# Layer 1 of a four-layer graph network: aggregate first, as a turned float32 product, then the weight

### Which function is being tuned?

```python
# x: (128 graphs, 64 nodes, 512 features), adj: (128, 64, 64), float32
x = layernorm(x + L0(x, adj))          # three hops with attention-like transition weights
# --- layer 1, where the change acts: three graph convolutions ---
def gcn(x, adj, W, b):
    support = einsum('bnf,fh->bnh', x, W)          # rows times weight
    return einsum('bnm,bmh->bnh', adj, support) + b  # then adjacency
y = relu(gcn(x, adj, W1, b1))
y = relu(gcn(y, adj, W2, b2))
x = layernorm(x + gcn(y, adj, W3, b3))
# --- layer 2: attention over 64 nodes; layer 3: per-node gate from (q . adj k) ---
x = layernorm(x + L2(x, adj))
x = layernorm(x + L3(x, adj))
```

### Which lines change?

Since adj (x W) = (adj x) W, layer 1 multiplies by the adjacency first. With the rows as stationary and the turned adjacency as moving operand, one float32 product gives (adj x) already turned (`turned`), so the transposes and the separate aggregate go. The product is split into `featT` and multiplied by the weight into `support_ps`; the bias is added in that PSUM bank by VectorE, and ScalarE's relu writes float32 rows to one of four `hidden_x` buffers. `adjT` is plain float32, one copy, loaded by two DMAs straight into its diagonal blocks, where it was loaded whole and split by ScalarE and VectorE. In layer 3, keys times adjacency is one float32 product where it was two float32r ones. PSUM banks are dealt out anew, `featT` indices of layers 2 and 3 shift by two (`late`), and the first two turns of layer 2 come after slots 19 and 20.

```diff
-        adjT = sb("adjT", [P, PAIRS, 2, P], F32R)
+        adjT = sb("adjT", [P, PAIRS, P])
+        more_x = sb("more_x", [P, 2, D])
+        hidden_x = [t[:, i] for t in (row_scratch, more_x) for i in range(2)]
-        support_ps, feat_ps, setup_ps = [bank[1], bank[7]], [bank[6], bank[0], bank[2], bank[4]], [bank[3], bank[5]]
+        turned_ps, support_ps, setup_ps = bank[0:2], bank[6:8], [bank[3], bank[5]]
...
-            sp.dma_start(adj_turned_raw[:], adj_turned).then_inc(s["adjT_loaded"], 16)
+            sp.wait_ge(s["pool_const"], 3)
+            for g in HALVES:
+                sp.dma_start(adjT[g, :, g], adj_turned[g]).then_inc(s["adjT_loaded"], 16)
... # TensorE
-            def turn1(q): ...            # turn(feat_ps[q % IN_FLIGHT], xs[:, q, :])
-            def turn_hidden(k): ...      # turn(feat_ps[...], row_scratch[:, k % 2, :])
-            def aggregate(k): ...        # mix(feat_ps[q % IN_FLIGHT], adjT[:, q], nodes[k % 3])
+            def turned(k):
+                x = xs[:, slot_pair(k), :] if slot_step(k) == 0 else hidden_x[k % IN_FLIGHT]
+                if slot_step(k) == 0:
+                    pe.wait_ge(s_norm[0], slot_pair(k) + 1)
+                else:
+                    pe.wait_ge(s["relu"], hidden_count(k - IN_FLIGHT))
+                if k < 2:
+                    pe.wait_ge(s["adjT_loaded"], 16 * 2)
+                    for part in ("edge_i", "y2_hi", "y2_lo"):
+                        pe.wait_ge(s[part], PAIRS)
+                else:
+                    pe.wait_ge(s["z_lo"], k - 1)
+                for c in range(C):
+                    cols = slice(c * P, (c + 1) * P)
+                    last = mm(turned_ps[k % 2][:, cols], x[:, cols], adjT[:, slot_pair(k), :], start=True, stop=True)
+                last.then_inc(s["z_mm"], 1)
+
+            def support(k):
+                pe.wait_ge(s["z_hi"], k + 1)
+                pe.wait_ge(s["z_lo"], k + 1)
+                if k < 2:
+                    pe.wait_ge(s[("edge_sum", "trans0T_lo")[k]], PAIRS)
+                else:
+                    pe.wait_ge(*support_read(k - 2))
+                if slot_pair(k) == 0:
+                    wait_split(pe, (GCN1, GCN2, GCN3)[slot_step(k)])
+                rows_times(support_ps[k % 2], k % 2, (w_gcn1, w_gcn2, w_gcn3)[slot_step(k)]).then_inc(s["support_mm"], 1)
... # TensorE, the steady order
-            for k in range(2, SLOTS):
-                support(k)
-                if slot_step(k - 2) < GCN_STEPS - 1:
-                    turn_hidden(k - 2)
-                elif turned_after(k) is not None:
-                    turn1(turned_after(k))
-                if k == SLOTS - 2:
-                    turn2(0)
-                    turn2(1)
-                aggregate(k - 1)
+            for k in range(2, SLOTS - 1):
+                turned(k + 1)
+                support(k)
                 for group in setup_after.get(k, ()):
                     setup(group)
+                if k in TURN2_SLOTS:
+                    turn2(TURN2_SLOTS.index(k))
             query(0, 0)
-            aggregate(SLOTS - 1)
+            support(SLOTS - 1)
... # TensorE, layer 3
-                mm(dst, adjT[:, p, H, :], k3[:, p % 2], start=True, stop=False)
-                mm(dst[:, 0, :], adjT[:, p, L, :], k3[:, p % 2, H], start=False, stop=True).then_inc(s["nbr3_mm"], 1)
+                mm(nbr3_ps(p), adjT[:, p, :], qk3[:, p % 2, 1], start=True, stop=True).then_inc(s["nbr3_mm"], 1)
... # ScalarE
+            def turned_high(k):
+                wait(act, s["support_mm"], k - 1)
+                high(feat(k % 2, H), chunks(turned_ps[k % 2]), s["z_mm"], k + 1, s["z_hi"])
-            def node_high(k): ...
-            def hidden_high(k): ...
+            def hidden_relu(k):
+                act.wait_ge(s["hidden"], hidden_count(k))
+                nc.scalar.activation(hidden_x[k % IN_FLIGHT], support_ps[k % 2], ACT.Relu).then_inc(s["relu"], 1)
+            for k in range(2, SLOTS - 1):
+                if slot_step(k - 1) < GCN_STEPS - 1:
+                    hidden_relu(k - 1)
+                turned_high(k + 1)
+                if k - 1 in TURN2_SLOTS:
+                    x2T_high(TURN2_SLOTS.index(k - 1))
... # VectorE
+            def turned_low(k):
+                low(feat(k % 2, L), chunks(turned_ps[k % 2]), feat(k % 2, H), s["z_hi"], k + 1, s["z_lo"])
-            def node_low(k): ...
-            def hidden_low(k): ...
             def hidden(k):
-                dve.wait_ge(s["gcn_mm"], k + 1)
-                ve.tensor_tensor(row_scratch[:, k % 2, :], feat_ps[slot_pair(k) % IN_FLIGHT], bias_gcn[slot_step(k)][:],
-                                 ALU.add).then_inc(s["hidden"], 1)
+                dve.wait_ge(s["support_mm"], k + 1)
+                ve.tensor_tensor(support_ps[k % 2], support_ps[k % 2], bias_gcn[slot_step(k)][:], ALU.add) \
+                    .then_inc(s["hidden"], 1)
```

More of the change, by code:

```diff
@@ L113, in build @@
         blocksT = [sb(f"blocksT{i}", [P, 2, P], F32R) for i in range(2)]
-        prod3 = sb("prod3", [P, 2, 2, N])
-        q3 = sb("q3", [P, 2, E3])
-        k3 = sb("k3", [P, 2, 2, E3], F32R)
+        prod3 = sb("prod3", [P, 2, N])
+        qk3 = sb("qk3", [P, 2, 2, E3])
         cols = sb("cols", [P, 640])
@@ L162, in y2_sources @@
             return tuple((ps[:, 0:LEAD], slice(cols.start, cols.start + LEAD)) for ps, cols in second_y2_parts)
-        support_ps, feat_ps, setup_ps = [bank[1], bank[7]], [bank[6], bank[0], bank[2], bank[4]], [bank[3], bank[5]]
-        q2_ps, scores_ps, mix_ps, value_ps = [bank[1], bank[7]], bank[5:7], [bank[0], bank[4]], [bank[2], bank[4]]
-        x3T_ps, weight3_ps, value3_ps, rest3_ps = bank[3], bank[5:7], [bank[0], bank[4]], [bank[1], bank[7], bank[2]]
+        turned_ps, support_ps, setup_ps = bank[0:2], bank[6:8], [bank[3], bank[5]]
+        q2_ps, scores_ps, mix_ps, value_ps = [bank[2], bank[6]], [bank[5], bank[7]], [bank[0], bank[4]], [bank[1], bank[4]]
+        x3T_ps, weight3_ps, value3_ps, rest3_ps = bank[3], [bank[5], bank[7]], [bank[0], bank[4]], [bank[2], bank[6], bank[1]]
         FIRST3 = (D + 2 * E3) // 2
@@ L173, in x2T_ps, with late @@
             return bank[5] if p == 1 else bank[3]
+        def late(p):
+            return p + 2
         def scores_of(p):
@@ L183, in nbr3_ps @@
         def nbr3_ps(p):
-            return weight3_ps[p % 2][:, 0:P].rearrange("p (a n) -> p a n", a=2)
+            return weight3_ps[p % 2][:, 0:E3]
         def w3_bc_ps(p):
@@ L203, in build @@
             alpha0 den0 inv0 trans0 trans0T_mm trans0T_hi trans0T_lo hop1_mm y1_hi y1_lo hop_mm hop_bias
-            adjT_loaded adjT_hi adjT_lo
-            turn1_mm x1_bias feat_hi feat_lo support_mm node_hi node_lo gcn_mm hidden turn_hidden_mm
+            adjT_loaded
+            x1_bias z_mm z_hi z_lo support_mm hidden relu
             x2T_mm x2T_hi x2T_lo x2_bias q2T_mm q2T_hi q2T_lo value_mm value_hi value_lo row_sum2 rowbias2 scores_mm
             scores2 exp2 attn2 inv2 probs2 probsT_mm probsT_hi probsT_lo mix_mm
-            x3T_mm x3T_hi x3T_lo rest3_mm q3 k3_hi k3_lo nbr3_mm w3 diag3 w3_bc_mm value3_mm
+            x3T_mm x3T_hi x3T_lo rest3_mm qk3 nbr3_mm w3 diag3 w3_bc_mm value3_mm
             neg3 exp3_all exp3 inv3 gate3 norm_rest
@@ L250, in build @@
         M_SLOT, V3_SLOT, V2_SLOT = 16, 18, 20
+        TURN2_SLOTS = (SLOTS - 5, SLOTS - 4)
         setup_after = {M_SLOT - 2: (ROW_WEIGHTS,), M_SLOT - 1: (CONST2,),
@@ L274, in hidden_count, with support_read @@
             return k // GROUP_SLOTS * (GROUP_SLOTS - IN_FLIGHT) + k % GROUP_SLOTS + 1
-        def turned_after(k):
-            return slot_pair(k + 2) if k + 2 < SLOTS and slot_step(k + 2) == 0 else None
+        def support_read(k):
+            if slot_step(k) == GCN_STEPS - 1:
+                return s_sum[1], slot_pair(k) + 1
+            return s["relu"], hidden_count(k)
         block = ctx.enter_context(nc.Block())
@@ L365, in _ @@
                 nc.gpsimd.memset(b[:], 0.0)
-            nc.gpsimd.memset(adjT[:].bitcast(F32), 0.0).then_inc(s["pool_const"], 1)
+            nc.gpsimd.memset(adjT[:], 0.0).then_inc(s["pool_const"], 1)
             def low_chunk(m, c):
@@ L391, in _, with residual_bias @@
             pool.wait_ge(s["bias_loaded"], 16 * 4)
-            def residual_bias(p, used, bias, done):
-                pool.wait_ge(used, p + 1)
+            def residual_bias(p, used, count, bias, done):
+                pool.wait_ge(used, count)
                 nc.gpsimd.tensor_tensor(xs[:, p, :], xs[:, p, :], bias[:], ALU.add).then_inc(done, 1)
@@ L405, in _ @@
                 if slot_step(k) == 0:
-                    residual_bias(slot_pair(k), s["turn1_mm"], bias_gcn3, s["x1_bias"])
+                    residual_bias(slot_pair(k), s["z_mm"], k + 1, bias_gcn3, s["x1_bias"])
                 if slot_step(k) == GCN_STEPS - 1:
@@ L409, in _ @@
             for p in range(PAIRS):
-                residual_bias(p, s["row_sum2"], bias_v2, s["x2_bias"])
```

(153 more changed lines are left out.)

32 lines of the change are left out of this document (3 added, 29 removed).

### Where does the old version spend its time?

One profiled execution on the slowest core, in us unless ns is written; L12 is line 12 of the kernel. 1 busy time (PEld: TensorE's weight loads), 2 busy tenths in 40 slices (PEclk: granted clock), 3 DMA queues, 4 the chain that ended last, 5 costly groups with the idle time before them and its releaser, 6 DMA issues.

```text
span 305.2 us, 4764 instructions; the slowest of 8 cores (304.6 to 305.3 us)
## 1 busy us (share of the span) xinstructions
PE 293.6 (96%) x1654; PEld 252.9 (83%) x1654; DVE 217.3 (71%) x611; ACT 133.3 (44%) x296; POOL 86.7 (28%) x94
## 2 busy tenths in 40 slices
PE   6999999999999999999999999999999999999990
PEld 4687888888877888888878888898989898999990
DVE  4756758866776675787893434688788878698775
ACT  3484235433453545336522235445333434346543
POOL 3153022202403039734740026514103031311111
PEclk9999999999999999999999999999999999999997
DMA  7997682304004000505404000000000000000113
GB/s 170 319 323 254 176 235 77 89 16 137 1 2 136 2 3 0 137 0 140 140 14 125 0 1 2 0 0 2 0 2 1 0 2 0 2 1 37 70 48 125
DMA packets 13140, 21.30 MB, mean 70 GB/s; under 512 B 2359, under 2 KB 3127, under 8 KB 13116
## 3 DMA queue, kind: packets, MB, share of 16 engines
q1 hardware_dynamic: 12960, 20.85, 23.5%
q10 hardware_dynamic: 156, 0.14, 0.1%
HBM read 18.89 MB, written 2.10 MB: 69 GB/s over the span
## 4 chain that ended last, share of the span: by engine, by line
PE 87%; DVE 5%; DMA 3%; SPq 1%; ACT 1%; issue 1%; DVEq 0%
PE bank L435 53%; PE bank L454 11%; PE bank L669 7%; PE bank L425 6%; PE bank L644 4%; DMA raw<-in_L_gnn_Wk_dram 3%; PE bank L446 3%; PE bank L692 1%; SPq L287 1%; DVE row_scratch L1360 1%; DVE blocks L1133 1%; DVE cols L1138 1%; DVE xs L1426 1%; PE bank L693 0%; ACT xs L848 0%
## 5 line engine op out<-in xcount | busy, mean ns | idle before, releaser
L834 ACT ACTIVATE nodes<-bank 128x512 fp32r<-128x512 f32 (+1 forms) x49 | 28.7, 587 | 68.6 <-PE bank L435 62.2
L1125 DVE TENSOR_TENSOR nodes<-bank,nodes 128x512 fp32r<-128x512 f32 x40 | 27.7, 691 | 33.9 <-ACT nodes L834 33.7
L435 PE MATMUL bank<-w_hop_q_v_qk,featT 128*128 128x320 f32 (+1 forms) x264 | 49.8, 338 | 0.0
L435 PE MATMUL bank<-w_gcn_v,featT 128*128 128x512 f32 x192 | 47.7, 397 | 0.0
L377 POOL TENSOR_TENSOR cols<-cols 128x1 f32<-128x1 f32 x32 | 18.0, 565 | 102.3 <-DVE cols L1145 102.3
L435 PEld LDWEIGHTS bank<-w_hop_q_v_qk,featT 128*128 128x128 f32 x264 | 41.9, 188 | 3.3
L435 PEld LDWEIGHTS bank<-w_gcn_v,featT 128*128 128x128 f32 x192 | 35.6, 188 | 8.1
L435 PE MATMUL bank<-w_hop_edge_gcn,featT 128*128 128x512 f32 (+2 forms) x240 | 42.1, 328 | 0.0
L435 PEld LDWEIGHTS bank<-w_hop_edge_gcn,featT 128*128 128x128 f32 x240 | 36.0, 189 | 4.7
L848 ACT ACTIVATE xs<-xs,cols 128x512 f32<-128x512 f32 (+1 forms) x32 | 25.3, 806 | 9.6 <-DVE cols L1150 9.6
L435 PE MATMUL bank<-w_gcn_m,featT 128*128 128x512 f32 x96 | 24.2, 401 | 0.0
(11 more groups left out here) (147 smaller groups left out, 508.7 us busy)
## 6 DMA issues: line engine op xcount, KB each, us to landing
raw<-in_L_gnn_Wk_dram SPq DMA_DIRECT2D x12, 256.0 KB, 9.1
raw<-in_L_gnn_W_dram SPq DMA_DIRECT2D x12, 256.0 KB, 7.6
xT_raw<-in_xT_dram SPq DMA_DIRECT2D x8, 256.0 KB, 4.9
xs<-in_x_dram SPq DMA_DIRECT2D x8, 256.0 KB, 7.9
out_dram<-xs SPq DMA_DIRECT2D x7, 256.0 KB, 2.0
raw<-in_L_gnn_Wv_dram SPq DMA_DIRECT2D x4, 256.0 KB, 9.1
raw<-in_L_gnn_Wq_w_dram SPq DMA_DIRECT2D x4, 256.0 KB, 3.8
raw<-in_L_gnn_Wk_w_dram SPq DMA_DIRECT2D x4, 256.0 KB, 3.8
```

The costliest lines, as they stand in the source:

```text
L435: last = mm(dst, featT[:, p % IN_FLIGHT, a, c, :], w[:, b, c, cols], start=c == 0 and i == 0, stop=stop and c == C - 1 and i == 2)
L834: return nc.scalar.activation(dst, src, ACT.Copy)
L1125: ve.tensor_tensor(dst, src, high.bitcast(F32), ALU.subtract).then_inc(done, 1)
```

### How fast was the old version?

| what | before |
|---|---|
| median of 3 runs | 308.45 us (307.92 to 308.51) |
| the profiled execution's own time | 307.29 us |
| its span, slowest core | 305.3 us (cores 304.6 to 305.3) |
| granted TensorE clock, mean | 0.992 to 0.997 |
| TensorE matmuls busy | 293.6 us (96%), 1654 instructions |
| VectorE busy | 217.3 us (71%), 611 instructions |
| ScalarE busy | 133.3 us (44%), 296 instructions |
| GpSimd busy | 86.7 us (28%), 94 instructions |
| chain that ended last | PE 87%, DVE 5%, DMA 3% |
| layer 1 in the trace | about 84 to 200 us |

### What was expected?

TensorE was taken to bound the kernel where the change acts, in layer 1. 308.45 - 6.5 (24 slots) - 0.7 (end of layer 0) = 301.2 us; predicted 301.3, 8 times in 10 between 299.7 and 303.8.

### What happened to the run time?

Change in run time: -2.4%.

| what | before | after |
|---|---|---|
| median time, runs side by side | 308.19 us (4 runs) | 300.63 us (4 runs, 300.54 to 301.13) |
| ratio after/before | | 0.9761, 95% interval 0.9739 to 0.9783 |
| the profiled execution's own time | 307.29 us | 300.54 us |
| its span, slowest core | 305.3 us | 298.7 us |
| granted TensorE clock | 0.992 to 0.997 | 0.990 to 0.995 |

The kernel became 7.6 us faster; 301.3 had been forecast, between 299.7 and 303.8.

A forecast was written before the change was run, and what follows sets the result against it.

The forecast's parts named there:

- The slot: Layer 1, each of 24 slots: TensorE time falls from 3.92 to 3.65 us, 0.27 less, 6.5 us in all.
- The end of layer 0: End of layer 0: turned(1) fills TensorE's 0.67 us idle before turn_trans(7), one VectorE split leaves; some 0.7 us saved.
- No new wait: Layer 1 slots: VectorE, busy 23.7 of 27 us, loses a 0.69 us subtraction per slot; the loop has slack.
- The way to the other side: Layer 1 slots: short float32 weight loads unhidden, 1.18 us a slot against 1.12, kernel near 309.9 us; chance of slower 0.04.

### Why was the prediction right, and where a term was off?

**The cause.** TensorE's own instruction time bounds layer 1, and the new order needs less of it. A slot (one graph convolution step of one pair of graphs) took 3.92 us: twelve weight matmuls 2.79, three aggregate matmuls 0.69, four transposes 0.44. It now takes 3.69: the same weight matmuls, 2.80, and eight float32 instructions, 0.89. Over 24 slots that is 24 x 0.23 = 5.5 us. That these are really on the path was tested by issuing one weight matmul of 0.23 us twice in every slot: the new kernel went from 300.63 to 306.18 us, 5.55 back of the 5.6 issued.

**The slot, forecast 0.27 us shorter, was 0.23 shorter.** This is the term that was mis-sized. The prediction scaled a 512-column float32 pair (0.86 us) down to 128 columns, 0.215 each, and got 0.86 for four; they take 0.89, and the gain of the slots was 5.5 us instead of 6.5 (0.03 us a slot is 0.7 of it; most of the rest is the weight matmuls, 2.80 where 2.79 was counted). The scaling came out nearly right by luck. With each product cut into two of 64 columns, the kernel took 321.19 us, and an instruction of 64 columns cost 0.108 us, as much as one of 128. So, as far as the widths 64, 128 and 512 show, 128 columns stand just at the point where a column rule and a floor per instruction meet; at 64 columns the same scaling would have been off by a factor of two. The nearest row for the forecast was the transposes, also at 0.109 an instruction and one after the other.

**The end of layer 0, forecast 0.7 us, was 0.6.** The prediction said that the first turned products would fill the 0.67 us in which TensorE waits for the last transition matrix, and that one split would leave VectorE's way there. From the start of hop2(7) to the start of support(0) it was 12.22 us (80.39 to 92.61) and is 12.56 (79.97 to 92.53), 0.34 more for 1.78 us of turned products in place of 0.87 us of transposes: 0.91 - 0.34 = 0.57 us gained.

**No new wait, forecast, was nearly so, with less room than the prediction thought.** It said that VectorE, one 0.69 us subtraction a slot lighter, has slack, and that no wait would be new. Two small ones are: 0.12 us in the chain ahead of the first weight product, and one slot of 3.99 us instead of 3.69, each for a low split that came late. When the subtraction was put back as extra work ahead of each low split, the kernel took 304.41 us, 3.8 more, mostly by waits ahead of four weight products; the others took it with almost no loss. With a VectorE operation of the same size, but with two SBUF operands, at the end of 21 slots, it took 307.38 us, and most of the loss fell ahead of four products again, behind VectorE's longest other operations, while slots in between kept their 3.69. So the lighter VectorE is no source of the gain where TensorE is busy without a break, but it is a condition of it: with the old number of VectorE operations about half of the gain would have been kept. The reading that failed was that of slack from a busy share over a stretch. It hides two things. VectorE idles 1.15 us of each slot between its bias add and its low split, waiting for two ScalarE operations in turn, which leaves 1.14 us of 3.69 for all other work; and the other work is spread unevenly, up to 1.85 us for one operation in a few slots and less in the rest.

**The way to the other side** was that weight loads of short float32 products would not hide, at 0.147 us each. At 128 columns the whole instruction, load and all, went at 0.111; that rival fell. Its price was misread: 0.59 us is the stretch that four overlapping loads cover together, while eight transposes with their eight loads took 0.87, 0.109 each. A milder form of it is true at 64 columns.

**The direct load of the adjacency** was given no time in the prediction, rightly: loaded whole and copied by ScalarE, the kernel took 300.44 us.

**The sum** of the parts found is 5.5 + 0.6 = 6.1 us. Measured directly, on the median of the eight cores, the end of layer 0 grew by 0.33 us (12.22 to 12.55), and the stretch from the first weight product of layer 1 to the first scores of layer 2 shrank by 6.64 (117.34 to 110.70): 6.3 us together. Nothing else moved by more than 0.3 us: layer 2 is unchanged, and layer 3, whose product with the adjacency was also changed, is 0.17 us shorter. The median core's span went from 304.9 (13 runs of the kernel before) to 298.5 us (4 runs of the kernel after), 6.4. The time is that of the slowest core, and there the two kernels differ by about 1 us more: in the kernel before the slowest core lay 1.05 us above the median core (median of 13 runs), after the change 0.25 (4 runs), and the time lay 2.06 above the slowest span and lies 1.84 above it now. Why the cores scatter less is open. The forecast of 301.3 us was near in part because this unforeseen 1 us stood against the 0.9 us by which the forecast parts, 7.2, were too large.

### What carries over to other kernels?

When one engine is busy without a break, price a rewrite by that engine's instructions, one slot against one slot, and take the price of a short instruction from rows of instructions as short, standing one after the other, not from a long one scaled down. Then count what the change takes off the other engines: a shorter slot leaves them less time too. Measure their room slot by slot, by the loop they are tied to, in-order idle time included, plus whatever else stands in that slot, and not by their busy share over a stretch.

### What did the runs show of the hardware that was not expected?

- In a row of float32 matmuls with 128x128 stationary operands, one instruction of 64 columns took 0.108 us and one of 128 columns 0.111; one of 512 columns took 0.43. Between 128 and 64 columns the time stopped falling. A pair of 64 columns standing alone between longer products took 0.17 us in the chain, 0.085 each, so the floor shows only in a row.
- A VectorE operation with two SBUF operands took 0.68 us alone and 1.6 to 1.8 us where a 512-column GpSimd operation in SBUF was already running, while the operations with a PSUM operand kept their 0.69. Where the VectorE operation began first, at 113.09 us against 113.11, it kept its 0.68, and the GpSimd one took 1.61 us where others took 1.28. The Trainium skill, "SBUF — State Buffer", section "SBUF: two separate sides", says that the port pair which the two engines share is an exclusive lock, which a VectorE operation with two SBUF inputs contends for against a GpSimd operation that reads SBUF, and that the one that starts first keeps it for its whole length; the lengths here agree with that.
- A short wait of TensorE shows in the chain only in part. With the subtraction put back, one wait reads 0.13 us, and the twelve matmuls behind it 3.03 instead of 2.80. From the start of the eight float32 instructions to the start of the twelve it was 1.18 us (108.78 to 109.96), where it is 0.81 without a wait (108.54 to 109.35 in the new kernel): the twelve began 0.37 us late, and the 0.23 is part of that delay and not a price on top of it. The chain counts the wait only from the modelled end of the matmul before, though the next one would have begun before that end.
